# VectorE's order in a two-half recurrent step: half 1's sum moved behind half 0's blend, half 1's blend ahead of half 0's outer product

### What is the reference?

```python
def step(S, inp):
    logits_t, k_t, v_t, beta_t, q_t = inp
    ...
    kn = k_t / (jnp.linalg.norm(k_t, axis=-1, keepdims=True) + 1e-06)
    retrieved = jnp.einsum('bnij,bnj->bni', S, kn)
    delta = v_t - retrieved
    outer = delta[..., :, None] * kn[..., None, :]
    S_upd = jnp.tanh(beta_t[..., None] * S + outer)
    w = uw[..., None, None]
    S_new = (1.0 - w) * S + w * S_upd
    Sq = jnp.einsum('bnij,bj->bni', S_new, q_t)
    block_out = Sq * (Sq * jax.nn.sigmoid(Sq))
    out_t = jnp.einsum('bn,bnd->bd', sm, block_out)
    return (S_new, out_t)

# around it
x = x + layernorm(cell(layernorm(x)))          # cell: projections, scan, projection out
x = x + layernorm(ffn(layernorm(x)))           # 128 -> 512 -> 512 -> 512 -> 128
```

### What does the change do?

VectorE's program of one step is ordered anew. The operations, their operands, their number and the semaphores they wait for stay; the other engines' programs are untouched. Per step g, VectorE's order (glue 0, 1, 2 are the three slots):

- before: product(0,g), sum(g-1), retrieve(0,g), glue 0, outer(0,g), blend(1,g-1), glue 1, product(1,g), glue 2, retrieve(1,g), blend(0,g), outer(1,g)
- after: product(0,g), glue 0, retrieve(0,g), blend(1,g-1), outer(0,g), product(1,g), glue 1, retrieve(1,g), glue 2, outer(1,g), blend(0,g), sum(g)

```diff
                         product(0, k, p)
-                        if g:
-                            add_decayed(g - 1)
-                        retrieve(0, k, p)
                     dve_between(p, 0, k)
                     if real(k):
-                        outer_product(0, g)
+                        retrieve(0, k, p)
                         if g:
                             blend(1, g - 1)
+                        outer_product(0, g)
+                        product(1, k, p)
                     dve_between(p, 1, k)
                     if real(k):
-                        product(1, k, p)
+                        retrieve(1, k, p)
                     dve_between(p, 2, k)
                     if real(k):
-                        retrieve(1, k, p)
+                        outer_product(1, g)
                         blend(0, g)
-                        outer_product(1, g)
+                        add_decayed(g)
                 if k == NC - 1:
-                    add_decayed(T - 1)
                     blend(1, T - 1)
```

### Where does the old version spend its time?

The page is one execution under the profiler, slowest core; times in us unless marked ns, Lnnn a source line. Parts: engine busy times, 40 slices in busy tenths (PEclk is TensorE's granted clock), DMA queues, the critical chain, the costliest instruction groups (busy, mean ns, idle before and its releaser), DMA issues.

```text
span 1293.6 us, 28983 instructions
## 1 busy us (share of the span) xinstructions
PE 953.9 (74%) x6786; PEld 828.7 (64%) x6786; DVE 1214.0 (94%) x6213; ACT 849.6 (66%) x2728; POOL 1004.8 (78%) x2108
## 2 busy tenths in 40 slices
PE   3366677777777777777777777777777777777786
PEld 1255566666666666666666666666666666666686
DVE  4999999999999999999999999999999999999941
ACT  3565667666777776667776667777676677766631
POOL 3788778888888888888888888888888888877732
PEclk9987799999999999999999999999999999999998
DMA  4311110111111011111101111111011111101000
GB/s 124 88 29 32 33 20 20 33 34 34 35 35 22 22 31 35 33 36 35 28 22 27 35 33 35 36 28 27 20 35 34 34 36 33 19 19 33 5 8 7
DMA packets 163132, 41.56 MB, mean 32 GB/s; under 512 B 135312, under 2 KB 152976, under 8 KB 162960
## 3 DMA queue, kind: packets, MB, share of 16 engines
q1 hardware_dynamic: 162960, 39.71, 14.0%
HBM read 28.46 MB, written 9.11 MB: 29 GB/s over the span
## 4 chain that ended last, share of the span: by engine, by line
DVE 70%; issue 15%; ACT 7%; PE 4%; SPq 2%; POOL 1%; DMA 1%; DVEq 0%; POOLq 0%; ACTq 0%
DVE S L787 22%; DVE Pk L753 17%; DVE PS L777 9%; DVE PS L769 6%; ACT PS L575 6%; DVE delta L759 5%; DVE cst L812 2%; DVE gate_t L827 2%; PE PS L1074 2%; PE PS L1125 1%; DVE bo L804 1%; SPq L316 1%; DVE shift L820 1%; DVE cmv L816 1%; SPq L395 1%
## 5 line engine op out<-in xcount | busy, mean ns | idle before, releaser
L447 POOL TENSOR_TENSOR bS<-S,vb_ring 128x96 f32<-128x96 f32 (+1 forms) x1024 | 417.4, 408 | 216.4 <-DVE S L787 211.9
L575 ACT ACTIVATE PS<-PS 128x96 f32<-128x96 f32 (+1 forms) x1024 | 267.8, 261 | 297.1 <-PE PS L1074 159.6
L570 ACT ACTIVATE G<-S,r_ring 128x96 f32<-128x96 f32 (+1 forms) x1024 | 406.7, 397 | 78.1 <-DVE S L787 29.0
L1074 PE MATMUL PS<-bS,ident 128*128 128x96 f32 x1024 | 246.6, 324 | 277.1 <-DVE PS L769 272.6
L1074 PEld LDWEIGHTS PS<-bS,ident 128*128 128x128 f32 x1024 | 160.8, 198 | 373.1 <-DVE PS L769 371.6
L438 POOL TENSOR_TENSOR Pq<-S,q_ring 128x256 f32<-128x256 f32 x512 | 377.6, 737 | 0.7 <-DVE S L787 0.7
L787 DVE SCALAR_TENSOR_TENSOR S<-PS,r_ring,G 128x96 f32<-128x96 f32 (+1 forms) x1024 | 349.7, 342 | 9.8 <-ACT PS L575 5.0
L1085 PE MATMUL PS<-Pq,ident 128*128 128x128 f32 x2048 | 275.8, 281 | 33.6 <-POOL Pq L438 33.6
L769 DVE TENSOR_TENSOR PS<-delta,PS 128x96 f32<-128x96 f32 (+1 forms) x1024 | 293.3, 286 | 2.2 <-issue 0.5
L753 DVE TENSOR_TENSOR Pk<-S,PS 128x96 f32<-128x96 f32 (+1 forms) x1024 | 286.0, 279 | 2.1
L759 DVE TENSOR_REDUCE delta<-Pk 128x3 f32<-128x99 f32 (+1 forms) x1024 | 286.0, 279 | 1.3
(11 more groups left out here) (97 smaller groups left out, 1062.9 us busy)
## 6 DMA issues: line engine op xcount, KB each, us to landing
q_ring<-q_scratch SPq DMA_DIRECT2D x32, 256.0 KB
kn_ring<-kn_scratch SPq DMA_DIRECT2D x32, 256.0 KB, 2.9
vb_scratch<-vb_st SPq DMA_DIRECT2D x32, 128.0 KB, 4.6
vb_ring<-vb_scratch SPq DMA_DIRECT2D x32, 128.0 KB, 2.1
bo_own<-bo SPq DMA_DIRECT2D x256, 8.0 KB, 1.9
x_in<-x_dram SPq DMA_DIRECT2D x32, 64.0 KB
kn_scratch<-kn_st SPq DMA_DIRECT2D x128, 16.0 KB
out_dram<-o_st SPq DMA_DIRECT2D x32, 64.0 KB
```

The source lines that it names most:

```text
L447: nc.gpsimd.tensor_tensor(bS[:, HALF[h]], S[:, (g - 1) % SR, HALF[h]], vb_ring[:, c % 2, 1, HALF[h], s].unsqueeze(2).to_broadcast([P, ROWS ...
L570: nc.scalar.activation(G[:, HALF[h]], S[:, (g - 1) % SR, HALF[h]], ACT.Copy, scale=r_ring[:, c % 2, 1, s:s + 1]).then_inc(G_ready[h], 1)
L575: nc.scalar.activation(U[h], pre[h], ACT.Tanh).then_inc(U_ready[h], 1)
L1074: nc.tensor.matmul(PS[:, A, 0:ROWS[0] * N], ident[:, :], bS[:, HALF[0]].rearrange("p i j -> p (i j)"), start=False, stop=True, skip_group_ ...
```

### How long did it take before?

| quantity | value |
|---|---|
| time, median of 3 runs | 1298.32 us (1296.75 to 1302.92) |
| the profiled execution: its time / its span | 1295.44 us / 1293.6 us |
| VectorE (DVE) busy | 1214.0 us, 94% |
| GpSimd (POOL) busy | 1004.8 us, 78% |
| TensorE (PE) busy | 953.9 us, 74% |
| ScalarE (ACT) busy | 849.6 us, 66% |
| chain that ended last: DVE / issue / ACT / PE | 70% / 15% / 7% / 4% |
| 16 steps, half 1's blend at 599.98 us to the one at 637.34 us | 37.36 us, 2.335 us a step |
| DVE's waits between 200 and 1200 us, sum of what is listed | 1.5 us |

### What did the forecast say?

The prediction took VectorE to bound the scan, 512 steps at 2.335 us. It put VectorE's order at nothing and blend 1's wait at 512 x 0.03 = 15 us, some 12 us after cover, giving 1310 us, between 1290 and 1326.

### Did it help?

Run time went up by 3.1%.

The kernel after took 1337.80 us (median of 4 runs, 1336.28 to 1338.78), the kernel before 1297.53 us beside it: 1.0306 times the time before, 95% interval 1.0286 to 1.0327. That is 40 us slower.

A forecast was written before the change was run, and what follows sets the result against it.

The forecast's parts named there:

- VectorE's own order: VectorE in the scan: glue pieces hide most dependent-pair latency in both orders, start-to-start distances total about 2.32 us; expected change nothing.
- Half 1's sum stands directly behind half 0's blend: ScalarE's scaling precedes the tanh, which starts at 0.62 instead of 0.58 us; blend 1 waits 0.03 us per step, 15 us.
- The discount for other work: Over the scan's 512 steps, other work covers part of blend 1's 15 us wait, leaving some 12 us.
- 0.69 us between half 1's sum and its blend: On VectorE, three pieces of the same sizes stand between sum and blend in the new order, so 0.69 us stays.
- The way to a faster kernel: Dependent VectorE pairs cost less than read and ScalarE keeps up: 0.03 us less a step, 1283 us; faster by over 0.5%: 0.22.

### Why was the prediction wrong?

The measured change is +40 us, 3.1%. The forecast was 1310 us, +12, between 1290 and 1326: the direction was right, the size too small by a factor of three, and the time lies outside the range.

- **VectorE's own order was put at nothing.** The reason given was that in both orders the three slots hold a small piece, which hides most of a dependent pair's latency, and that the distances from start to start add up alike. This step failed. It took the duration of every operation as fixed wherever it stands, and did not ask what GpSimd runs beside it. In the new order slot 1 stands 0.70 us and slot 2 about 1.05 us behind half 1's blend, under GpSimd's decay and its product with q. Five router operations whose inputs and output lie in SBUF took 578, 364, 255, 251 and 249 ns where they had taken 294, 172, 165, 159 and 159, 24.0 us in all, and they ended 0.01 to 0.04 us after the GpSimd operation then running. With four of them, and a comparison next to one, given a second input in PSUM and nothing else moved, the soft weights took 210 ns instead of 578 and a turn of 16 steps 0.58 us less, 18.6 us in 32 turns; the same edit in the kernel before changed nothing (0.9997 of its time). The Trainium skill, SBUF — State Buffer, "Who interferes with whom", has the rule: a VectorE operation in a mode that uses both port pairs, or one with two inputs in SBUF beside a GpSimd operation that reads SBUF, contends with GpSimd, and whoever comes second is blocked until the other's instruction is over; a reduce never contends. By that rule, the trace agrees: the two small reduces kept their 142 to 150 ns, one of them wholly under GpSimd's product, and the operation with two SBUF inputs was slowed (255 ns). Which mode the four one-input operations ran in, no trace shows.
- **Half 1's sum stands directly behind half 0's blend, ScalarE scales half 0's old state ahead of the tanh, and half 1's blend therefore waits 0.03 us in every step: 15 us, some 12 us in all.** Right in mechanism and nearly in size. The forecast's own distances, 0.62 - 0.58, give 0.04 us; it went on with 0.03. The tanh started 0.62 us behind half 0's blend, as forecast, and plain steps grew by 0.03 to 0.05 us. With the tanh put ahead of the scaling and VectorE untouched, plain steps were again 2.32 us and a turn 0.51 us shorter, 16 us in 32 turns. The discount for other work that might cover the wait was not there.
- **0.69 us between half 1's sum and its blend stays.** Nearly so; it became 0.71 us, for the reason of the point before.
- **The way to a faster kernel, dependent pairs that cost 0.03 us a step less (1283 us).** Not seen: with both losses taken away the kernel took 1297.90 us, 0.9998 of before.

The main cause of the 40 us is two losses together, about half each (0.58 and 0.51 us of a turn): VectorE's small operations moved under GpSimd's operations and were held by them, and half 1's blend had to wait because its tanh was held up behind a scaling in ScalarE's order. Both taken away, the time is that of before; the same two edits in the kernel before gave 1.0028 of its time, so they repair this order and improve no other. Each taken away alone gave back 10.4 and 14.1 us of time, less than the 18.6 and 16 us of the median turn. The traces put most of the missing 8 and 2 us in turns in which VectorE waited for a feed-forward product at a granted clock of 0.50 (9 and 6 such turns, against 4 in the kernel after); no run isolates this.

### What carries over to other kernels?

When an operation is moved, look at what GpSimd runs at its new time: an operation on VectorE with a single input and an output in SBUF, or with two inputs there, took 1.5 to 2.1 times as long here, and no wait is listed for it. Not every one did: small reduces and operations on a single column kept their time. Compare the durations of small groups before and after, not only the waits. A result that is handed over sooner can be worth nothing, and may cost, if the engine that takes it has another piece ahead of it in its own order; move that order with it.

### What did the hardware show that was not expected?

- An operation of 4 columns on VectorE was stretched to 578 ns under a GpSimd operation of 730 ns, and with an unused second input in PSUM (`bypass`) it took 210 ns in the same place.
- In a loop bound by VectorE, TensorE's granted clock mattered: at 0.50 a product took 1.97 instead of 1.08 us, and VectorE waited 0.78 us for it.
